# Two transformer layers with routed experts on one core: GpSimd's indirect DMAs spread over a step

### What is the reference?

```python
x = x + tanh(g_xattn[0]) * attention0(layernorm(x), ctx, ctx)   # 16 heads of 8, biases
x = x + tanh(g_ffn[0]) * experts0(layernorm(x))                 # 8 experts, 2 chosen for each token
x = x + tanh(g_xattn[1]) * attention1(ctx, ctx, layernorm(x))   # 16 heads, one 8 x 8 weight, mask
x = x + tanh(g_ffn[1]) * experts1(layernorm(x))                 # 4 experts, 1 to 4 for each token

def experts0(x):
    probs = softmax(x @ router_w.T)
    top_p, top_i = top_k(probs, 2)
    top_p = top_p / (sum(top_p) + 1e-8)
    for e in range(8):
        w_e = sum(where(top_i == e, top_p, 0))
        out = out + w_e * (gelu(x @ W1[e] + b1[e]) @ W2[e] + b2[e])
```

### What was edited?

GpSimd's step is put in another order. In steps 0 to 31 it waits for the first row maxima (max_done) and issues the first indirect DMA, for the low parts of the maxima (low_done) and issues the second, for the first subtraction (sub_done) and issues the third, then does ve and rs, issues the fourth, and does the sum xc last. In a step of the table LAST_ROWS the list of DMAs is cut in four in the same way: six become 1, 2, 1 and 2. In the steps before 0 and after 31 the order of sum, power and DMAs stays. In layer 1 the indices of a gather are copied at the start of a step.

```diff
--- before.py
+++ after.py
@@ -575,21 +575,19 @@
                                         orow[g.layer][:, :].unsqueeze(1).to_broadcast([P, 2, DM]),
                                         ALU.add).then_inc(xc_ready, 1)
 
-            def scatter(g, slots):
-
-                pool.wait_ge(pos_ready, g.block(1))
-                pool.wait_ge(xn2_ready, g.count(2, 2))
-                carry(lambda: touch(g.par), g.at())
-                for slot in slots:
-                    for t in range(2):
-                        if g.in_main():
-                            i = 2 * (g.k % RB) + t
-                            where = pos[g.k // RB % 2][:, slot, i:i + 1]
-                        else:
-                            i = 2 * g.par + t
-                            where = pos_end[:, (g.k - MAIN) // 2, slot, i:i + 1]
-                        nc.gpsimd.indirect_dma_start(lists, bass.IndirectOffsetOnAxis(ap=where, axis=0),
-                                                     xn2r[:, g.k % STEPS, t, :], None).then_inc(scattered[g.k % STEPS], 16)
+            def scatter(g, slot, t):
+
+                if (slot, t) == (0, 0):
+                    pool.wait_ge(pos_ready, g.block(1))
+                    pool.wait_ge(xn2_ready, g.count(2, 2))
+                if g.in_main():
+                    i = 2 * (g.k % RB) + t
+                    where = pos[g.k // RB % 2][:, slot, i:i + 1]
+                else:
+                    i = 2 * g.par + t
+                    where = pos_end[:, (g.k - MAIN) // 2, slot, i:i + 1]
+                nc.gpsimd.indirect_dma_start(lists, bass.IndirectOffsetOnAxis(ap=where, axis=0),
+                                             xn2r[:, g.k % STEPS, t, :], None).then_inc(scattered[g.k % STEPS], 16)
 
             def split(src, high, low, out_sem, number, spot=0):
 
@@ -617,40 +615,59 @@
                 if g.k in (30, 31):
                     split_chunk(0, g.k - 30)
 
-            def gather(g):
-
-                i = g.par
+            def places_of(g):
 
                 wait(pool, comb_done, g.at(2, -2))
-                carry(lambda: touch(2), g.at())
-                nc.gpsimd.tensor_copy(gi[i][:, :].rearrange("p (s t) -> p s t", s=2),
+                nc.gpsimd.tensor_copy(gi[g.par][:, :].rearrange("p (s t) -> p s t", s=2),
                                       place[:, :, sl(g.at(2), 2)]).then_inc(gi_ready, 1)
-                pool.wait_ge(gi_ready, g.at(1, 1))
-                carry(lambda: touch(3), g.at())
-                for s_ in range(2):
-                    for t in range(2):
-                        c = 2 * s_ + t
-                        nc.gpsimd.indirect_dma_start(ysb[i][:, s_, t, :], None, louts,
-                                                     bass.IndirectOffsetOnAxis(ap=gi[i][:, c:c + 1], axis=0)
-                                                     ).then_inc(gathered[i], 16)
+
+            def gather(g, slot, t):
+
+                c = 2 * slot + t
+                if c == 0:
+                    pool.wait_ge(gi_ready, g.at(1, 1))
+                nc.gpsimd.indirect_dma_start(ysb[g.par][:, slot, t, :], None, louts,
+                                             bass.IndirectOffsetOnAxis(ap=gi[g.par][:, c:c + 1], axis=0)
+                                             ).then_inc(gathered[g.par], 16)
+
+            def rows_moved(g, quarter):
+
+                if g.layer == 1:
+                    if g.plus(4).real():
+                        gather(g.plus(4), quarter // 2, quarter % 2)
+                elif g.k in LAST_ROWS:
+                    rows = [(k, slot, t) for k, *slots in LAST_ROWS[g.k] for slot in slots for t in range(2)]
+                    n = len(rows)
+                    for k, slot, t in rows[n * quarter // 4:n * (quarter + 1) // 4]:
+                        scatter(Group(0, k, 0), slot, t)
+                elif g.plus(-8).real():
+                    scatter(g.plus(-8), quarter // 2, quarter % 2)
 
             def step(g):
                 def have(d):
                     return g.plus(d).real()
 
-                if have(-1):
-                    rows_plus_constant(g.plus(-1))
-                if have(-2) or have(2):
+                if g.layer == 1 and have(4):
+                    places_of(g.plus(4))
+                if g.real():
+                    pool.wait_ge(max_done, g.count(4, 1))
+                    rows_moved(g, 0)
+                    pool.wait_ge(low_done, g.count(1, 1))
+                    rows_moved(g, 1)
+                    pool.wait_ge(sub_done, g.count(2, 1))
+                    rows_moved(g, 2)
                     inverse_deviations(g)
-                if g.layer == 0:
-                    if g.k in LAST_ROWS:
-                        for k, *slots in LAST_ROWS[g.k]:
-                            scatter(Group(0, k, 0), slots)
-                    elif have(-8):
-                        scatter(g.plus(-8), (0, 1))
+                    rows_moved(g, 3)
+                    if have(-1):
+                        rows_plus_constant(g.plus(-1))
                 else:
-                    if have(4):
-                        gather(g.plus(4))
+                    if have(-1):
+                        rows_plus_constant(g.plus(-1))
+                    if have(-2) or have(2):
+                        inverse_deviations(g)
+                    for quarter in range(4):
+                        rows_moved(g, quarter)
+                if g.layer == 1:
                     split_first(g)
 
             nc.gpsimd.memset(mask_in, 0.0).then_inc(mask_clear, 1)
```

### What does the profiler show before the change?

The page is one execution under the profiler, slowest core; times in us unless marked ns, Lnnn a source line. Parts: engine busy times, 40 slices in busy tenths (PEclk is TensorE's granted clock), DMA queues, the critical chain, the costliest instruction groups (busy, mean ns, idle before and its releaser), DMA issues.

```text
span 1239.8 us, 39913 instructions
## 1 busy us (share of the span) xinstructions
PE 1156.3 (93%) x13429; PEld 965.5 (78%) x13429; DVE 910.0 (73%) x3144; ACT 717.3 (58%) x1554; POOL 552.6 (45%) x708
## 2 busy tenths in 40 slices
PE   6899999999965999999996999999999988999998
PEld 4677777777752999999993677777777767999997
DVE  4678887887866454555543788888888878988887
ACT  4677777777740555555551566666666654444443
POOL 2113555555676344434346555555555441212120
PEclk9899999999986999999997899999999999999999
DMA  6222211111112222222224222222222200000000
GB/s 190 66 77 86 85 53 53 53 54 53 53 40 92 71 76 76 72 76 76 74 60 119 69 69 69 66 68 67 69 67 61 59 2 1 26 25 17 25 17 26
DMA packets 105029, 76.25 MB, mean 62 GB/s; under 512 B 35384, under 2 KB 89400, under 8 KB 104888
## 3 DMA queue, kind: packets, MB, share of 16 engines
q1 hardware_dynamic: 96696, 57.58, 16.6%
q0 software_dynamic: 8192, 16.79, 4.3%
HBM read 50.21 MB, written 23.07 MB: 59 GB/s over the span
## 4 chain that ended last, share of the span: by engine, by line
PE 77%; DVE 6%; issue 6%; ACT 4%; POOL 3%; SPq 2%; DMA 1%; DVEq 0%; ACTq 0%; POOLq 0%
PE ps_m L1674 10%; PE ps_m L1461 10%; PE ps_p L1449 7%; PE ps_s L1421 6%; PE ps_s L1411 5%; PE ps_p L1558 4%; PE ps_m L1558 4%; PE ps_s L1660 3%; PE ps_s L1662 3%; PE ps_s L1661 3%; PE ps_s L1483 3%; PE ps_s L1501 3%; PE ps_s L1546 2%; PE ps_s L1548 2%; PE ps_s L1547 2%
## 5 line engine op out<-in xcount | busy, mean ns | idle before, releaser
L935 DVE TENSOR_REDUCE mx<-ps_s 128x8 f32<-128x512 f32 x256 | 169.1, 682 | 50.6 <-PE ps_s L1411 50.4
L1461 PEld LDWEIGHTS ps_m<-Vbd,PT 128*64 128x64 f32 x4096 | 140.2, 138 | 57.6 <-issue 57.0
L1449 PE MATMUL ps_p<-cst,Pr 128*128 128x128 f32 x1024 | 158.6, 279 | 5.5 <-ACT PT L692 5.0
L1461 PE MATMUL ps_m<-Vbd,PT 128*64 128x18 f32 x4096 | 163.7, 213 | 0.1
L692 ACT ACTIVATE PT<-ps_p 128x512 f32<-128x512 f32 x256 | 153.2, 599 | 15.4 <-PE ps_p L1449 13.8
L764 ACT ACTIVATE Kbd<-ps_s,c 128x512 f32<-128x512 f32 x128 | 87.7, 688 | 114.2 <-PE ps_s L1548 114.2
L549 POOL TENSOR_TENSOR spare<-spare 1x1 f32<-1x1 f32 x100 | 20.5, 205 | 291.6 <-DVE b1s L1279 151.8
L633 POOL DMA_INDIRECT w1a<-louts,gi x128 | 124.9, 976 | 38.9 <-issue 29.5
L1674 PE MATMUL ps_m<-xn3T 128*128 128x128 f32 x1152 | 139.9, 275 | 0.0
L558 POOL TENSOR_TENSOR ve<-mv,eps 128x4 f32<-128x4 f32 x72 | 17.1, 238 | 271.6 <-DVE mv L884 271.5
L722 ACT ACTIVATE Pr<-ps_s 128x512 f32<-128x512 f32 x128 | 73.1, 596 | 111.9 <-PE ps_s L1421 108.2
(11 more groups left out here) (208 smaller groups left out, 2748.3 us busy)
## 6 DMA issues: line engine op xcount, KB each, us to landing
ctxg<-in_ctxT SPq DMA_DIRECT2D x64, 256.0 KB
xn3T<-lists SPq DMA_DIRECT2D x72, 128.0 KB, 2.1
louts<-xn3T SPq DMA_DIRECT2D x72, 128.0 KB, 1.8
Kbd<-in_ctxT SPq DMA_DIRECT2D x512, 8.0 KB
out<-x SPq DMA_DIRECT2D x16, 256.0 KB, 2.3
w1a<-in_L_ffn_W SPq DMA_DIRECT2D x8, 256.0 KB, 3.3
w2a<-in_L_ffn_W SPq DMA_DIRECT2D x8, 256.0 KB, 3.9
w1a<-louts,gi POOLq DMA_INDIRECT x128
```

The lines of the kernel that those rows point to most:

```text
L935: V.tensor_reduce(mx[g.par][:, q, :], per_key(ps_s[:, q, :]), AX, ALU.max).then_inc(max_done, 1)
L1449: ins = turn(ps_p[:, c % 2, P * i:P * i + P], Pr[g.par][:, j // 2, col:col + P], ident)
L1461: ins = mm((bank7, bank6)[pr][S * b:S * b + S, VW * j:VW * (j + 1)], PT[c][:, P * i + S * b:P * i + S * b + S], Vbd[g.par][:, 2 * pr + b, ...
```

### How fast was the old version?

| | us |
|---|---|
| median of three runs | 1246.64 |
| the runs | 1426.29, 1245.01, 1246.64 |
| the profiled execution | 1241.63 |
| its span | 1239.8 |

### What happened to the run time?

The edit hardly moved the run time (+0.32%).

The changed kernel takes 1245.57 us (median of 42 runs, 1241.98 to 1255.46), beside 1241.80 us for the kernel before in its 42 runs of the same sessions; the median of its first three runs, 1246.64 us, lay higher. The ratio is 1.0032, 95% interval 1.0019 to 1.0045: about 4 us slower, where about 5 us faster was forecast. The ratio leaves out two slow executions of the kernel before, 1311.92 and 1426.29 us.

A forecast was written before the change was run, and what follows sets the result against it. TensorE was taken to set the pace of a step of about 10.4 us, with GpSimd late at the end of layer 0; -4.2 - 1 + 0.5, about -5 us from 1246.64, gave 1242 us, 8 times in 10 between 1235 and 1249.

The forecast's parts named there:

- The row sum moves by half a step, with a step to spare.: Ordinary steps: GpSimd's sum xc, done later, still comes a step before it is needed; no cost was put on it.
- An ordinary step gains next to nothing.: Ordinary steps, paced by TensorE: 1 us gained in all, from sums no longer falling on VectorE's cast of the maxima.
- Worth 4.2 us at the end of layer 0, 0.5 us returned.: Layer 0, step 31: four scatters ahead of the power gain 4.2 us; double portions in steps 28 to 31 return 0.5.
- The way to the other side that was named: All 64 steps: GpSimd, tied to three waits, hands over the power 0.2 us too late; +9 us, 1255 us; no chance given.

### Why was the prediction wrong?

**The main cause.** The change moves GpSimd's row sum (xc, 0.73 us) from the start of a step to its end, behind the power (rs). That holds also for steps 29 to 31 of layer 1, in which GpSimd splits the expert weights and the first rows into high and low parts (two operations of 2.35 us or of 1.3 us) behind the power as well, so that the splits end later. While GpSimd works through these, VectorE's normalisation of the same step can't finish; TensorE waits for it longer (1.84 us in place of 0.97 in step 29, 2.17 in place of 1.53 in step 32), and behind the last pause its granted clock falls from 2.4 to 1.2 GHz. The steps from 29 to 33 take 44.19 us in place of 37.73. The kernel before with nothing but these three sums moved is slower by a ratio of 1.0053 (1.0032 to 1.0075), and the changed kernel with the three put back comes to 0.9989 (0.9974 to 1.0005).

**The step that failed: "The row sum moves by half a step, with a step to spare."** With this the prediction put the sum's new place at nothing. It is true for the one who reads the sum, and it is the wrong question. The sum was judged by its own reader, and not by what now has to queue behind it on GpSimd. In most steps that is nothing. In three it is the splits, which the code of the step shows on its last line. No term of the forecast had them, and they cost 6.5 us in the trace.

**"An ordinary step gains next to nothing."** The prediction allowed a gain of 1 us in all. Right that little would change: twenty steps of layer 1 take 211.10 us before and 211.47 after. The sum left VectorE's cast of the maxima (mean 387 ns to 175) and met the normalisation (mean of one 375 ns to 477, 192 of them), and neither reached TensorE, which sets the pace there. A kernel with the sum ahead of the waits in all steps kept this collision (mean 483 ns), for the sum then starts right behind the last DMA of the step before, and its ratio was 0.9994 (0.9973 to 1.0015).

**"Worth 4.2 us at the end of layer 0, 0.5 us returned."** The prediction let four of step 31's six scatters go ahead of its power, which ends GpSimd's backlog, and allowed 0.5 us for two scatters in a row ahead of the power in steps 28 to 31. Right in mechanism, off in size. The backlog fell away and the gap from the power of step 31 to that of step 32 shrank by 3.6 us (9.58 to 5.99). But the two scatters in a row, with a third behind them, made the deviation sum (ve), and so the power, 1.0 us late in step 28 and again in 29, and these steps grew by 0.98 and 0.85 us: 1.8 us returned, not 0.5. The new order in these four steps of layer 0 alone gave 0.9980 (0.9960 to 1.0000), 2.5 us, where 3.7 were forecast.

**The way to the other side that was named** (three new waits in each of 64 steps hand over the power late, 9 us) did not happen: the ordinary steps kept their pace. The kernel became slower in a place that the prediction had not looked at.

**The number.** The measured 1245.57 us lies near the forecast of 1242 and inside its range, and that is luck. The forecast was taken from 1246.64 us, the median of three runs, and the same kernel has a median of 1241.80 us in 42; from there the forecast would have been 1237.

**The clock.** In two profiles with the sum behind the power in the split steps the pause of step 32 was 2.12 and 2.17 us, and the clock was 0.50 behind it in both. Of four profiles of other kernels, with a pause of 1.53 to 1.56 us there, it fell in one. With six matmuls put into the pause of the changed kernel it stayed at 1.00, and the step behind took 6.97 us in place of 11.27. So about 4.3 of the 6.5 us in the trace are the clock, and 2.2 the longer waits. The Trainium skill, TensorE: Matmul & The Clock Gate, section What's actually happening, knows two states, 1.2 and 2.4 GHz, set by how busy TensorE has been; the traces agree, with 1.00 and 0.50 as the levels. How much of the measured times is the clock stays open: the filled pause brought 1.0016 (0.9995 to 1.0038), and that overlaps the changed kernel's 1.0019 to 1.0045; four of its twelve runs still took 1246.53 to 1248.53 us.

**How VectorE is held.** The two normalisations of step 29 after, by line (count: shortest, median and longest ns, first and last start):

```profile
L906 DVE TENSOR_SCALAR xn<-x,mv,rs x2: 1784/2142/2500, 987.7 to 989.4; 128x128 f32<-128x128 f32 x2
```

The first ends with GpSimd's first split (989.43), the second with the second split (991.86): each of VectorE's instructions, 0.3 us of work, waits for one whole instruction of GpSimd. The Trainium skill, SBUF — State Buffer, section Who interferes with whom, says that the two engines share a pair of ports, that `tensor_scalar` and `cast` may need it, that whoever comes first holds it for the whole instruction, and that `tensor_reduce` never contends. The trace agrees: the two normalisations took 1784 and 2500 ns here and 0.51 to 0.62 us as a pair in quiet steps, while the maxima (`tensor_reduce`) kept their mean of 682 and 683 ns.

### What carries over to other kernels?

When an operation moves on an in-order engine, ask not only who reads its result, but what now stands behind it, and do so in the exceptional steps (the first, the last, those with one-time work), not only in the ordinary one. Here VectorE's casts and normalisations waited for whole GpSimd tensor operations, so the long ones on GpSimd want a stretch in which VectorE does other things. An operation put first in a step, with nothing to wait for, starts right behind the last one of the step before, so read in the trace where an edit has put it before a verdict rests on it. A wait that looks small by itself (0.6 us more of a pause of TensorE) can be followed by a stretch at half the clock, which cost 4.3 us here, so look at the granted clock behind each pause that a change makes longer.

### What did the runs show of the hardware that was not expected?

Two GpSimd operations back to back (0.08 us between them) don't shut VectorE out for both: the instruction that waits gets through at the end of the first, and the next one waits for the second. With two normalisations and two splits the pair took 4.21 us in place of 0.6. GpSimd's indirect DMA instructions did nothing of the kind: in step 28 of layer 0 of the kernel before, where six scatters stand in a row, the normalisations beside the first two took 0.60 to 0.62 us a pair. And a pause of the same 1.5 us was followed by the lower clock in one profile and not in three others.
